# A 128-row product ahead of every score group of two unmasked attentions

## The chip, the cores and the metric

The kernel runs on one core of one Trainium2 chip. Its metric is device time in microseconds (us) for one whole execution. TensorE (PE) multiplies, VectorE (DVE) and ScalarE (ACT) read its results out of PSUM banks and work on them, GpSimd (POOL) helps, and SyncE (SP) issues transfers. Each engine runs its own list of instructions in order and meets the others at semaphores.

## The reference, cut to what matters

A four-layer network works on `x` (16 batches, 128 tokens, 256 channels) with a context of 128 tokens per batch. Each layer is a cross attention and then a feed-forward block:

```
x = x + tanh(g_xattn[0]) * xattn0(ln(x), ctx, pos)    # 32 heads of 8, rotary, no mask
x = x + tanh(g_ffn[0])   * ffn0(ln(x))                # quantised
x = x + tanh(g_xattn[1]) * xattn1(ln(x), ctx, mask)   # 16 heads of 128
x = x + tanh(g_ffn[1])   * ffn1(ln(x))                # holds a causal attention: 16 heads of 16
x = x + tanh(g_xattn[2]) * xattn2(ln(x), ctx)         # 16 heads of 128
x = x + tanh(g_ffn[2])   * ffn2(ln(x))
x = x + tanh(g_xattn[3]) * xattn3(ln(x), ctx)         # 16 heads of 16, two key segments ("dca")
x = x + tanh(g_ffn[3])   * moe(ln(x))
```

Attention is softmax(q k / sqrt(d)) v for each head. The causal one sets the scores of later tokens to a huge negative number; the rotary and the dca attention have no mask.

## The kernel before

The program is a row of blocks, one after the other. `small_attention` builds three of them: "rope" (layer 0), "causal" (inside layer 1's feed-forward block) and "dca" (layer 3). The change touches this function alone.

Work is done batch by batch. The heads of a batch fall into `NS` groups of four heads: 8 groups in rope, 4 in causal and in dca. One group's scores fill one PSUM bank, [128, 4 heads x 128]. Each group is computed twice: `score` makes query-by-key scores, of which DVE takes the row maximum (L853), and `score_t` makes them again with keys and queries swapped and the maximum subtracted, for ACT to exponentiate (L972, or L984 and L985 in rope). Then `av` multiplies the result by the values (L693 in rope, L688 elsewhere).

The inner length of a score product is short: the head size three times over, as each operand is held in a high and a low part, so 24 rows in rope and 48 in causal and dca, with 2 to 4 more rows in `score_t`. Each head's rows start at a multiple of `SL` = 4 * HD partitions, 32 in rope and 64 in the others. Of group u it is `j = u % PER` that picks this start, so that neighbouring groups stand on different partitions of the array.

The order is written out by hand. A period has NS slots (u = 0 to NS-1), and a table `OFF` says in which slot a stage of which group falls. In a slot an engine takes the stages in the order of `STAGES`: on PE `turn_max`, `score` of group u, `score_t` of group u-1 (its offset is NS+1), `av` of an older group, `turn`, `turn_out`, `out_`, `value`, `project`. On DVE the order is `attended`, `add`, `score`, `split`, `pad_max`, `vsplit`, `heads`. `turn` (L612) and `turn_max` (L629) are transposes, `project` (L572 with L558 or L560) and `value` make the query, key and value of a coming batch, `turn_out` and `out_` (L710, L724) finish an old one.

What PE waits for: `score` for `s_max`, DVE's maximum two groups back (one back in dca, which has one bank for it); `score_t` for `p_exp` two groups back; `project` for `qk_pad`, the end of DVE's `heads` of the batch before; the `av` of the first group of a batch for `o_tok`, the end of DVE's `attended` of the batch before.

Only the causal attention starts a bank with another product: L644 and L662 multiply the 128x128 identity by the mask, in bf16, with all 128 rows and 512 columns, and the score products then add to it (`start=not causal`).

Of the kernel before, what the change touches and what calls it, by code (L numbers as in the profile page):

```python
# [78 lines left out]
def build(nc, x_in, ctxT_in, pos_in, mrow_in, mcol_in, gates_in, weights, wo_in, modb_in, experts_in, out):  # L79
    with ExitStack() as ctx:  # L80
# [96 lines left out]
        def begin(turns, **per):  # L177

            for name, n in per.items():
                named[name].begin(n, turns)  # L180
# [178 lines left out]
        def small_attention(s, tg, NH, HD, kind, MODT=None):  # L359
# [12 lines left out]
            seg, causal = kind == "dca", kind == "causal"  # L372
# [18 lines left out]
            LOOP0 = 3  # L391
            LOOPS = (BATCH + FIRSTP - LOOP0) // 3
            S_BANK = (0, 0) if seg else (0, 1)
            begin(BATCH, copied=1, ctx_loaded=0 if causal else 16 * len(segs), qk_ps=1, v_ps=1, qk_pad=1, qkT_ps=4,
                  qkT_sb=4, v_sb=1, s_ps=NS, s_max=NS, m_pad=1, mT_ps=2, mT_sb=2, st_ps=NS, p_exp=NS, p_two=NS * parts, p_three=NS * parts, v_one=int(parts), av_ps=NS,
                  o_tok=1, oT_ps=1, oT_sb=1, out_ps=1, x_done=1, rstd_in=2 * seg, rstd_out=2 * seg,
# [4 lines left out]
            with nc.Block() as block:  # L401
# [143 lines left out]
                def _(pe):  # L545
# [86 lines left out]
                    def score(b, u, r):  # L632
                        j, half = u % PER, u // PER
                        if u == 0:
                            pe.wait_ge(qkT_sb.sem, qkT_sb.at(b, 4))

                        d = 1 if seg else 2
                        if u >= d:
                            pe.wait_ge(s_max.sem, s_max.at(b, u - d + 1))
                        elif not (isinstance(b, int) and b == 0):  # L640
                            pe.wait_ge(s_max.sem, s_max.at(b - 1, NS + u - d + 1))
                        bank = PS[S_BANK[u % 2]]
                        if causal:
                            pe.matmul(bank[:, :].rearrange("p (h c) -> p h c", h=4), IDENTB[:, :],  # L644
                                      CAUSAL[:, 0, :].unsqueeze(1).broadcast_to([P, 4, P]), start=True, stop=False,
                                      skip_group_check=True)
                        rows = slice(SL * j, SL * j + MR)
                        for c in range(4):
                            ins = pe.matmul(bank[:, c * P:(c + 1) * P], qT[rows, r, 4 * half + c, :],  # L649
                                            kT[rows, r, 4 * half + c, :], start=not causal, stop=True, skip_group_check=True)  # L650
                        ins.then_inc(s_ps.sem, 1)

                    def score_t(b, u, r):
                        j, half = u % PER, u // PER
                        pe.wait_ge(mT_sb.sem, mT_sb.at(b, half + 1))
                        if u >= 2:
                            pe.wait_ge(p_exp.sem, p_exp.at(b, u - 1))
                        elif not (isinstance(b, int) and b == 0):
                            pe.wait_ge(p_exp.sem, p_exp.at(b - 1, NS + u - 1))
                        bank = PS[2 + u % 2]  # L660
                        if causal:
                            pe.matmul(bank[:, :].rearrange("p (h c) -> p h c", h=4), IDENTB[:, :],  # L662
                                      CAUSAL[:, 1, :].unsqueeze(1).broadcast_to([P, 4, P]), start=True, stop=False,
                                      skip_group_check=True)
                        rows = slice(SL * j, SL * j + MR + NM)
                        for c in range(4):
                            ins = pe.matmul(bank[:, c * P:(c + 1) * P], kT[rows, r, 4 * half + c, :],  # L667
                                            qM[rows, r, 4 * half + c, :], start=not causal, stop=True, skip_group_check=True)
                        ins.then_inc(st_ps.sem, 1)
# [57 lines left out]
                    def mod(b, n, r):  # L727
# [3 lines left out]
                        for c in range(KD):  # L731
                            ins = pe.matmul(PS[7][0:MODK, 0:TOK], a[:, c, :], aT[:, c, :], start=(c == 0), stop=(c == KD - 1))
                        ins.then_inc(q_ps.sem, 1)

                    run(pe, dict(score=score, score_t=score_t, av=av, turn=turn, turn_max=turn_max, turn_out=turn_out,
                                 out=out_, mod=mod, value=value, project=project))

                @block.vector
                def _(dve):
# [105 lines left out]
                    def score(b, u, r):  # L845
                        ch = chain[0]
                        j, half = u % PER, u // PER
                        dve.wait_ge(s_ps.sem, s_ps.at(b, u + 1))
                        S = PS[S_BANK[u % 2]][:, :].rearrange("p (h c) -> p h c", h=4)
                        for a, (lo, hi) in enumerate(segs):  # L850
# [1040 lines left out]
        def modulation(first):  # L1891
# [7 lines left out]
        program = [  # L1899
            lambda: norm_block(1, first=True),  # L1900
            lambda: small_attention(0, 0, 32, 8, "rope"),
            lambda: norm_block(2, "quant"),
            lambda: quant_block(1, 4),
            lambda: norm_block(3),
            lambda: big_attention(2, 1, "mask"),
            lambda: norm_block(4, "rms", 5),
            lambda: small_attention(3, None, 16, 16, "causal", MODT=modulation(True)),
            lambda: ffn_block(3, "mod", 1, 5, MODT=modulation(False)),
            lambda: norm_block(5),
            lambda: big_attention(4, 2, "rms"),  # L1910
            lambda: norm_block(6),
            lambda: ffn_block(5, "plain", 1, 6),
            lambda: norm_block(7),
            lambda: small_attention(6, 3, 16, 16, "dca"),
            lambda: norm_block(None),
            lambda: router_block(7, 7),
# [113 lines left out]
```

## Time and profile before

| what | value |
|---|---|
| time, median of 3 runs | 3740.66 us (3739.06 to 3742.12) |
| the profiled execution | 3742.22 us, of which the trace spans 3740.4 us |
| PE busy | 3148.2 us, 84% |
| DVE busy | 2078.7 us, 56% |
| ACT, POOL busy | 1218.3 us, 859.0 us |
| mean granted PE clock | 0.847 of full speed |

The page gives a row of 40 slices of 93.5 us each, in tenths, of which two matter here:

```profile
PE   5777764499998699999799899887588869999999
PEclk7566656699999787879899999988677669999999
```

The rope attention is in slices 1 to 6, the causal one in slices 14 to 18, dca in slices 29 to 33. In the first and the last of these PE is busy some seven tenths and its clock is granted for six or seven tenths. In the large attentions and feed-forward blocks both are at nine.

How to read the rows further down: a row of the timeline is a start, a duration, the engine, the line, what is written from what, the shape, and how many instructions were merged. "24*128" is the part of the array that is used, rows times columns. A bracket is idle time before the row and who ended it. The clock is told as a share of 2.4 GHz: 0.50 is 1.2 GHz.

### The profile page before, as it was taken

Reading aid. Unit: us, or ns where it says so; the run is one execution under the profiler, and the core shown is the slowest. Engines: PE = TensorE matmul, PEld = TensorE weight load, DVE = VectorE, ACT = ScalarE, POOL = GpSimd, SP = SyncE. Lnnn points to the kernel's source line nnn. Section 1 sums busy time; section 2 is a strip of 40 time slices with the busy share of each in tenths; the row PEclk is TensorE's granted clock in tenths of the full one; section 3 lists DMA queues with packets and bytes.
Section 4 is the critical chain, followed back from the end, with each engine's and each line's share of the span. In section 5 each row is a group of like instructions: output and inputs, shape, how many; then the busy total and the mean of one; then the engine's idle time right before and its main releaser. Section 6 shows DMA issues by size and latency. Waiting matters only on the chain. (4 is left out here: it accounts for less than half of the span.)

```text
span 3740.4 us, 56125 instructions
## 1 busy us (share of the span) xinstructions
PE 3148.2 (84%) x19986; PEld 2562.4 (69%) x19986; DVE 2078.7 (56%) x4451; ACT 1218.3 (33%) x2067; POOL 859.0 (23%) x639
## 2 busy tenths in 40 slices
PE   5777764499998699999799899887588869999999
PEld 4666652288887577778466666677466758888888
DVE  5777777532324422236555565556677446666666
ACT  2444432234442222322355555421132212222221
POOL 2333330011111000011233333231333113222231
PEclk7566656699999787879899999988677669999999
DMA  1000000100001000000100000001000000000000
GB/s 60 4 4 4 3 35 0 72 4 3 3 0 45 0 1 0 1 4 1 59 2 1 3 1 1 18 6 36 4 4 3 2 17 35 17 17 34 17 0 23
DMA packets 13337, 50.75 MB, mean 14 GB/s; under 512 B 5953, under 2 KB 9025, under 8 KB 9874
## 3 DMA queue, kind: packets, MB, share of 16 engines
q1 hardware_dynamic: 13202, 48.90, 3.6%
q8 instruction: 91, 1.49, 0.2%
q14 instruction: 44, 0.36, 0.0%
HBM read 46.80 MB, written 2.10 MB: 13 GB/s over the span
## 5 line engine op out<-in xcount | busy, mean ns | idle before, releaser
L1485 PE MATMUL PS<-XHI,WHI 128*128 128x512 f32 x896 | 355.5, 397 | 34.1 <-POOL WLO L1563 32.0
L1554 ACT ACTIVATE H<-PS 128x512 f32<-128x512 f32 x224 | 134.2, 599 | 746.6 <-PE PS L1485 746.6
L1485 PE MATMUL PS<-XHI,WLO 128*128 128x512 f32 x896 | 353.3, 394 | 0.0
L1485 PE MATMUL PS<-XLO,WHI 128*128 128x512 f32 x896 | 350.7, 391 | 0.0
L853 DVE TENSOR_REDUCE nmax<-PS 128x4 f32<-128x512 f32 (+1 forms) x320 | 180.8, 582 | 299.6 <-PE PS L649 292.1
L1602 DVE TENSOR_TENSOR H<-H,PS 128x512 f32<-128x512 f32 x224 | 154.0, 687 | 310.6 <-ACT H L1554 308.1
L1569 POOL TENSOR_TENSOR XLO<-XNT,XHI 128x1024 fp32r<-128x1024 f32 x59 | 150.4, 2549 | 657.8 <-ACT XHI L1531 657.8
L1607 DVE TENSOR_TENSOR HLO<-H,HHI 128x512 fp32r<-128x512 f32 x224 | 261.6, 1168 | 7.7
L1501 PE MATMUL PS<-WLO,HHI 128*128 128x256 f32 x896 | 253.5, 283 | 0.0
L1501 PE MATMUL PS<-WHI,HLO 128*128 128x256 f32 x896 | 253.4, 283 | 0.0
L1501 PE MATMUL PS<-WHI,HHI 128*128 128x256 f32 x896 | 253.1, 283 | 0.0
L1077 POOL TENSOR_TENSOR PR<-PR,STAT 128x512 f32<-128x512 f32 x128 | 133.3, 1041 | 509.6 <-DVE STAT L1270 509.6
L649 PEld LDWEIGHTS PS<-kT,qT 24*128 24x128 f32 (+1 forms) x1024 | 179.2, 246 | 103.7 <-issue 71.2
L1259 DVE TENSOR_REDUCE STAT<-PS 128x4 f32<-128x512 f32 x128 | 88.4, 691 | 284.1 <-PE PS L1165 284.1
L649 PE MATMUL PS<-kT,qT 24*128 24x128 f32 (+1 forms) x1024 | 220.4, 349 | 25.5 <-DVE nmax L853 25.4
L1198 PE MATMUL PS<-WO,QT 128*128 128x256 f32 x1024 | 240.1, 379 | 0.0
L667 PE MATMUL PS<-qM,kT 26*128 26x128 f32 (+2 forms) x1024 | 226.8, 356 | 0.0
L535 POOL TENSOR_TENSOR p<-pres,p 128x512 bf16<-128x512 f32 x128 | 148.7, 1162 | 327.2 <-DVE p L868 327.2
L1485 PEld LDWEIGHTS PS<-XHI,WHI 128*128 128x128 f32 x896 | 170.5, 190 | 67.1 <-POOL WLO L1563 20.3
L972 ACT ACTIVATE pT<-PS 128x512 f32<-128x512 f32 x128 | 76.5, 597 | 417.2 <-PE PS L688 413.5
L1198 PEld LDWEIGHTS PS<-WO,QT 128*128 128x128 f32 x1024 | 190.3, 190 | 23.5
L667 PEld LDWEIGHTS PS<-qM,kT 26*128 26x128 f32 (+2 forms) x1024 | 185.5, 253 | 22.3 <-issue 22.0
(262 smaller groups left out, 7122.4 us busy)
## 6 DMA issues: line engine op xcount, KB each, us to landing
WREG<-experts SPq DMA_DIRECT2D x8, 1536.0 KB, 6.1
WREG<-weights SPq DMA_DIRECT2D x4, 1536.0 KB, 8.1
WREG<-weights SPq DMA_DIRECT2D x2, 2129.0 KB, 10.6
WREG<-weights SPq DMA_DIRECT2D x2, 2048.5 KB, 9.6
WO<-wo SPq DMA_DIRECT2D x2, 2048.0 KB, 7.6
WREG<-weights SPq DMA_DIRECT2D x2, 1540.0 KB, 8.3
WREG<-weights SPq DMA_DIRECT2D x2, 1089.0 KB, 6.4
WREG<-weights SPq DMA_DIRECT2D x2, 1088.0 KB, 8.3
```

The source lines that it names most:

```text
L535: pool.tensor_tensor(p3[:, u % 4, :], pres[:, u % 2, :], p2[:, u % 4, :], ALU.subtract).then_inc(p_three.sem, 1)
L649: ins = pe.matmul(bank[:, c * P:(c + 1) * P], qT[rows, r, 4 * half + c, :], kT[rows, r, 4 * half + c, :], start=not causal, stop=True, ski ...
L667: ins = pe.matmul(bank[:, c * P:(c + 1) * P], kT[rows, r, 4 * half + c, :], qM[rows, r, 4 * half + c, :], start=not causal, stop=True, ski ...
L853: ins = dve.tensor_reduce(dst, S[:, :, lo:hi], AX, ALU.max, negate=True)
L1077: pool.tensor_tensor(pr, pr, psums[:, t % 2, :].unsqueeze(2).broadcast_to([P, 4, P]), ALU.mult).then_inc(p_norm.sem, 1)
L1198: ins = pe.matmul(PS[5][:, 0:DIM], OTS[:, t % 2, c * P:(c + 1) * P], wo[:, 4 * part + c, :], start=(part == 0 and c == 0), stop=(part == 3 ...
L1485: ins = pe.matmul(bank[:, :], gate_or_up(wt, a, which, k, f), xt[:, t % 2, k, :], start=(k == 0 and m == 0 and not (mod and which == 0)), ...
L1501: ins = pe.matmul(bank[:, b % 2 * DIM:(b % 2 + 1) * DIM], ht[:, n % 2, tok], down(wt, a, f), start=(f == 0 and b % 2 == 0 and m == 0), sto ...
L1554: act.activation(H[:, n % 2, :], PS[n % 2][:, :], ACT.Silu).then_inc(silu_done.sem, 1)
L1569: pool.tensor_tensor(XLO[:, t % 2, :, :], XNT[:, :, g * GT:(g + 1) * GT], XHI[:, t % 2, :, :].bitcast(F32), ALU.subtract).then_inc(x_lo.se ...
L1602: ch.link(dve.tensor_tensor(h, h, PS[2 + n % 2][:, :], ALU.mult))
L1607: dve.tensor_tensor(HLO[:, n % 2, :], h, HHI[:, n % 2, :].bitcast(F32), ALU.subtract).then_inc(h_done.sem, 1)
```

## The change

In the two unmasked attentions each group of scores now also has the mask's product in front of it, into the bank that the group is about to fill. The score products themselves keep `start=not causal`, which is true here, so each of them overwrites its part of the bank and the added product leaves nothing behind.

```
+            FULL_ROWS = not causal
...
                         bank = PS[S_BANK[u % 2]]
-                        if causal:
+                        if causal or FULL_ROWS:
                             pe.matmul(bank[:, :].rearrange("p (h c) -> p h c", h=4), IDENTB[:, :],
                                       CAUSAL[:, 0, :].unsqueeze(1).broadcast_to([P, 4, P]), start=True, stop=False,
                                       skip_group_check=True)
...
                         bank = PS[2 + u % 2]
-                        if causal:
+                        if causal or FULL_ROWS:
                             pe.matmul(bank[:, :].rearrange("p (h c) -> p h c", h=4), IDENTB[:, :],
                                       CAUSAL[:, 1, :].unsqueeze(1).broadcast_to([P, 4, P]), start=True, stop=False,
                                       skip_group_check=True)
```

The waits at the head of `score` and `score_t` now stand ahead of the added product. There are 16 * 8 * 2 = 256 added products in rope and 16 * 4 * 2 = 128 in dca, each with its own load of 128 columns of weights. Nothing is added on another engine. The line numbers of the changed kernel are 2 higher from here on.

On PE, in a slot of rope with a `turn` (L693 is `av`, L612 is `turn`), before:

```order
L693 MATMUL PS<-v_2,p_2 128x9 x24
L612 MATMUL PS<-IDENT,qp 128x128 x4
L649 MATMUL PS<-kT,qT 128x128 x4
L667 MATMUL PS<-qM,kT 128x128 x4
L693 MATMUL PS<-v_2,p_2 128x9 x24
```

and now:

```order
L695 MATMUL PS<-v_2,p_2 128x9 x24
L614 MATMUL PS<-IDENT,qp 128x128 x4
L646 MATMUL PS<-CAUSAL,IDENTB 128x512
L651 MATMUL PS<-kT,qT 128x128 x4
L664 MATMUL PS<-CAUSAL,IDENTB 128x512
L669 MATMUL PS<-qM,kT 128x128 x4
L695 MATMUL PS<-v_2,p_2 128x9 x24
```

The four products of `score` and the four of `score_t` stood next to each other; now the second added product stands between them.

On PE, in a slot of dca's loop (L629 is `turn_max`, L688 is `av`; register instructions set addresses), before:

```order
L629 MATMUL PS<-IDENT,qp 128x128 x4
L639 REGISTER_ALU
L649 MATMUL PS<-kT,qT 128x128 x4
L659 REGISTER_ALU
L667 MATMUL PS<-qM,kT 128x128 x4
L688 MATMUL PS<-vs,pT 128x34 x4
```

and now:

```order
L631 MATMUL PS<-IDENT,qp 128x128 x4
L643 REGISTER_ALU
L646 MATMUL PS<-CAUSAL,IDENTB 128x512
L651 MATMUL PS<-kT,qT 128x128 x4
L659 REGISTER_ALU
L664 MATMUL PS<-CAUSAL,IDENTB 128x512
L669 MATMUL PS<-qM,kT 128x128 x4
L690 MATMUL PS<-vs,pT 128x34 x4
```

The same happened here: one added product ahead of each half of the slot, and nothing else moved.

## Rows read from the trace of the kernel before

**Rows 1.** Windows of rope, causal, dca: stretch, length, busy of each engine, PE clock.

```profile
60.00:545.00 485.00, 369.00 (x4646) 308.62 (x4645) 363.91 (x771) 201.97 (x378) 162.36 (x152) 0.59 0.01 3
1270.00:1600.00 330.00, 317.39 (x1735) 251.46 (x1734) 93.36 (x235) 93.34 (x186) 4.83 (x12) 0.81 0.00 0
2660.00:3005.00 345.00, 281.88 (x1636) 231.56 (x1636) 220.88 (x684) 100.46 (x186) 94.92 (x53) 0.71 0.01 3
```

**Rows 2.** Timeline of PE in rope, where a period begins and ends.

```profile
233.16 0.78 PE L693 MATMUL PS<-v,p 128*128 128x9 bf16 x24 [5.36 <-DVE otok L920]
...
240.59 1.91 PE L724 MATMUL PS<-WREG,oT 128*128 128x256 f32 x4
...
249.04 0.61 PE L693 MATMUL PS<-v,p 128*128 128x9 bf16 x18
...
263.90 0.78 PE L693 MATMUL PS<-v,p 128*128 128x9 bf16 x24 [5.37 <-DVE otok L920]
...
477.96 0.78 PE L693 MATMUL PS<-v,p 128*128 128x9 bf16 x24 [5.28 <-DVE otok L920]
```

**Rows 3.** Windows: PE-led and DVE-led parts of rope's period, then causal.

```profile
203.90:216.00 12.10, 12.10 (x120) 10.18 (x120) 6.91 (x13) 6.25 (x12) 4.60 (x4) 0.50 0.01 3
249.20:263.90 14.70, 6.76 (x133) 5.83 (x131) 13.88 (x34) 5.68 (x11) 5.40 (x6) 0.67 0.02 6
1425.90:1442.30 16.40, 16.40 (x62) 13.20 (x61) 4.15 (x11) 2.95 (x5) 0.00 (x0) 0.51 0.00 0
```

**Rows 4.** Timeline of PE in rope: both score groups of a slot, low clock.

```profile
203.95 0.47 PE L649 MATMUL PS<-kT,qT 24*128 24x128 f32 x1
203.96 0.47 PE L667 MATMUL PS<-qM,kT 26*128 26x128 f32 x1
...
205.01 0.80 PE L693 MATMUL PS<-v,p 128*128 128x9 bf16 x24
```

**Rows 5.** The same, full clock.

```profile
219.49 0.33 PE L649 MATMUL PS<-kT,qT 24*128 24x128 f32 x1
...
220.09 0.76 PE L693 MATMUL PS<-v,p 128*128 128x9 bf16 x24
```

**Rows 6.** Timeline of PE in causal: both groups, full clock.

```profile
1401.84 0.38 PE L644 MATMUL PS<-CAUSAL,IDENTB 128*128 128x512 bf16 x1
1402.15 0.66 PE L649 MATMUL PS<-kT,qT 48*128 48x128 f32 x4
1402.74 0.39 PE L662 MATMUL PS<-CAUSAL,IDENTB 128*128 128x512 bf16 x1
1403.65 1.06 PE L688 MATMUL PS<-vs,pT 128*128 128x17 f32 x8
```

**Rows 7.** Timeline of PE in causal: low clock, up to the next projection.

```profile
1425.98 0.63 PE L644 MATMUL PS<-CAUSAL,IDENTB 128*128 128x512 bf16 x1
1426.55 1.11 PE L649 MATMUL PS<-kT,qT 48*128 48x128 f32 x4
1427.59 0.61 PE L662 MATMUL PS<-CAUSAL,IDENTB 128*128 128x512 bf16 x1
1429.18 1.89 PE L688 MATMUL PS<-vs,pT 128*128 128x17 f32 x8
...
1439.30 1.91 PE L572 MATMUL PS<-WREG,xs 128*128 128x256 f32 x4
```

**Rows 8.** Waits of dca: waiting, waited for, total us, times, longest.

```profile
PE PS L572 <- DVEq L843: 44.8, 11, 4.8
```

**Rows 9.** Windows of dca: eight even periods, then the tail.

```profile
2749.00:2912.00 163.00, 129.82 (x849) 105.76 (x849) 122.95 (x377) 50.36 (x96) 56.59 (x32) 0.80 0.02 4
2921.00:3003.00 82.00, 72.71 (x373) 62.40 (x373) 29.59 (x100) 22.68 (x42) 5.71 (x2) 0.60 0.00 1
```

**Rows 10.** Timeline of PE in dca: two projections, eight periods apart.

```profile
2748.66 2.08 PE L572 MATMUL PS<-WREG,xs 128*128 128x256 f32 x4 [4.38 <-DVEq L843]
...
2911.73 2.04 PE L572 MATMUL PS<-WREG,xs 128*128 128x256 f32 x4 [4.09 <-DVEq L843]
```

More of the change, by code:

```diff
@@ L393, in small_attention @@
             S_BANK = (0, 0) if seg else (0, 1)
+            FULL_ROWS = not causal
             begin(BATCH, copied=1, ctx_loaded=0 if causal else 16 * len(segs), qk_ps=1, v_ps=1, qk_pad=1, qkT_ps=4,
@@ L642, in score @@
                         bank = PS[S_BANK[u % 2]]
-                        if causal:
+                        if causal or FULL_ROWS:
                             pe.matmul(bank[:, :].rearrange("p (h c) -> p h c", h=4), IDENTB[:, :],
@@ L660, in score_t @@
                         bank = PS[2 + u % 2]
-                        if causal:
+                        if causal or FULL_ROWS:
                             pe.matmul(bank[:, :].rearrange("p (h c) -> p h c", h=4), IDENTB[:, :],
```

## The prediction

> **What bounds the kernel now.** I read the windows of the three small attentions first [rows 1]. Rope takes 485 us with PE busy for 369 and a granted clock of 0.59; dca takes 345 us with PE busy for 282 and 0.71; the causal one, which has the added product already, takes 330 us with PE busy for 317 and 0.81. So in the two that change neither PE nor DVE is full on average, and the question is which waits for which, and where.
>
> The timeline of rope gives the answer by its period. From one wait of the first `av` of a batch to the next are 30.7 us [rows 2]: the starts at 233.16 and 263.90, and eight periods to 477.96. The period has two parts. From 233.2 to 249.1 PE leads: it has no gaps, the clock is low until late in this part (0.50 in the window that shows it, PE busy for 12.10 of 12.10), and DVE is busy for 6.91 of these 12.10 us, so it waits for scores [rows 3]. In this part lie the slots u = 5, 6 and 7 and the first score group of u = 0. From 249.2 to 263.9 DVE leads: busy for 13.88 of 14.70, with PE busy for 6.76, and at the end PE stands for 5.37 us until DVE has written `otok` [rows 2, 3]. Work added to PE costs time in the first part and is free in the second, as long as 7.9 us of idle time last.
>
> Dca has a period of 20.4 us, eight of them between the projections at 2748.66 and 2911.73 [rows 10]. PE is busy for 129.82 us of them, 16.2 a period, at a clock of 0.80 [rows 9]. Its idle time, some 4.2 us a period, stands ahead of the projection, which waits for DVE's `heads`: 44.8 us in 11 waits [rows 8]. There is less cover here than the page's share of busy time suggests.
>
> **What one pair of score groups costs.** This is the term that carries the sum. Before, the four products of `score` and the four of `score_t` run side by side: they start at 203.95 and 203.96, on 24 and 26 rows of different parts of the array, and `av` begins at 205.01. That is 1.06 us for eight products at the low clock [rows 4], and 0.60 us at the full one, 219.49 to 220.09 [rows 5]. In the causal attention a 128-row product stands between the two groups. It uses all rows, so it can't start until the first group is through, and the second group can't start beside it. There the same slot reads product, group, product, group: 1401.84 to 1403.65, 1.81 us at the full clock [rows 6], and 1425.98 to 1429.18, 3.20 us at the low one [rows 7]. A pair therefore costs 1.21 us more at the full clock and 2.14 us more at the low one. Of the 2.14 the two products themselves are 0.57 each (1425.98 to 1426.55), 1.1 together; the rest is the lost overlap. That causal's groups have 48 rows where rope's have 24 should not matter: four products take 1.04 us at 48 rows (1426.55 to 1427.59 [rows 7]) and 1.06 us at 24 [rows 4], both at the low clock.
>
> The Trainium skill, TensorE: Matmul & The Clock Gate, section "Wait — 56ns, not 53.3ns?", gives 215.7 ns warm and 426.7 ns cold from the start of one 512-column product to the next. By that price alone a pair would grow by 0.43 or 0.85 us, and the sum below would come to a bit over a third of what it does, about +50 us. The rows say that this counts the product and misses what it separates.
>
> **Rope.** In the PE-led part three whole pairs (u = 5, 6, 7) stand at the low clock: 3 x 2.14 = 6.4 us. The first group of u = 0 is at full clock: its scores came after 0.60 us and now come after 0.31 + 0.59 = 0.90 (from the starts at 1401.84, 1402.15 and 1402.74 [rows 6]), 0.3 us more. Together +6.7 a period. Against it: the clock rises in this part once the long projections have run, late in u = 7. The added product of u = 7 stands right behind the four 256-column products of 240.59 [rows 2], and could make the rise come earlier in some periods. Where it does, the pair of u = 7 is 1.4 us cheaper (3.20 against 1.81) and what follows it as much again. I take this for four periods in ten, -1.1 on the mean, and so +5.6 a period.
>
> The DVE-led part: four pairs more on PE, 6.76 us of work plus 4 x 1.21 = 4.8 at full clock, 11.6, or plus 4 x 2.14 = 8.6 at the low one, 15.3, against 14.7. The clock there is 0.67, so it lies between, at about 14. I take nothing, and +1.5 a period for the upper bound. No other engine is given work, and the waits ahead of `score` are met here long before, so `split` on DVE and POOL and the exponentials on ACT see later data only by the 1 to 2 us that these idle times hold.
>
> There are 14 such periods (waits for `otok` from 77.5 on, every 30.7 us): 14 x 5.6 = 78 us. After 477.96 the last batches drain with PE in the lead at the low clock: four slots with a pair, 4 x 2.14 = 8.6, and eight with one group, 8 x 0.57 = 4.5; three first slots with one group, 1.7. Rope: +93 us. Bounds: below, the clock full throughout. Then the PE-led part, 15.9 + 6.7 = 22.6 at the low clock, shrinks as the pair does (3.20 to 1.81) except for `av`, which takes 0.80 and 0.76 us at either clock [rows 4, 5]: about 14.0, -1.9 a period, -27 in all. Above: no early rise and the DVE-led part overrun, 93 + 14 x 1.1 + 14 x 1.5 = +130.
>
> **Dca.** 16.2 us of PE work a period, at a clock of 0.80, which is six tenths of the time at the full and four tenths at the low level. Four pairs at that mixture are 4 x (0.6 x 1.21 + 0.4 x 2.14) = 6.3, so 22.5 us of work. The causal attention, which is bound by PE in this way, is busy for 96% of its time [rows 1], so the period becomes 23.4 us against 20.4: +3.0, the idle time ahead of the projection used up. Ten periods of this kind: +30. The first three have a wait of up to 4.8 us [rows 8] and single groups: +1. In the tail, 82 us at a clock of 0.60, PE is idle for 9.3 us [rows 9]; eleven pairs at mostly the low clock are 21 us, less the idle time: +12. Dca: +43. Bounds: with the clock full, 16.2 us shrink to 13.4 and with 4.8 more are 18.3, DVE's chain bounds, and the projection, now cold after its wait at 2.08 us [rows 10], would be faster by at most 1.5: -15. With a clock of 0.65, 18.3 us of work at full clock take 26.1, over 0.96 27.2: +68, and +88 with the tail.
>
> Sum: 93 + 43 = +136 us. The profiled execution took 3742.2 us, 1.6 over the median of the runs: 3742.2 + 136 - 1.6 = 3877 us.
>
> **The rivals.**
> 1. The clock rises and pays for the products (faster). In causal it is granted at 0.81 against 0.59 and 0.71 [rows 1], and that is the case for it. PE would have to be at the full level through rope's PE-led part; it breaks even where 14.0 us of work fit 15.9, at a granted clock of about 0.84 there. Then -27 and -15: 3699 us. Against it: causal with these very products and PE busy for 16.40 of 16.40 us stayed at 0.51 from 1425.9 to 1442.3 [rows 3], and rose only behind its projection at 1439.30 [rows 7]; rope before shows the same with PE full at 0.50. Being busy does not raise the clock here, nor do two such products a slot. The Trainium skill, TensorE: Matmul & The Clock Gate, section "What's actually happening", says the default is throttled and how busy PE has been releases it. By that rule a PE without gaps would run at full speed, and this rival would win; both windows speak against it. 7%.
> 2. The rise comes early in every period of rope, and dca hides the rest. Rope is 14 x (6.7 - 2.8) + 15 = +70, dca +10: 3821 us. For it: dca has 4 us of idle time a period to lose first. Against: causal kept its stretches at the low clock. 15%.
> 3. The clock gets worse, since slots are longer and the full-row projections rarer: the upper bounds, +130 and +88, 3959 us. For it: the 0.50 of rope's PE-led part. 15%.
> 4. The products do not part the groups, or fill only idle time: no change, 3741 us. The 0.31 us between 1401.84 and 1402.15 [rows 6] speak against it. 3%.
>
> **How the numbers follow.** The forecast has 60% and gives 3877. The range goes from short of the second rival to the third: 3795 to 3960. A difference under 0.2%, 7.5 us, can't be told from no change. Faster by more: 7%, the first rival. Within: 2%, as the fourth rival can end a little above. Slower: 91%.
>
> **What the changed profile would show.** Right: in rope L651 and L669 no longer start together, the slot's pair takes 3.2 us at the low clock, the waits for `otok` of 5.4 us shrink to near nothing, the period is 34 to 38 us, and ACT and DVE are busy as long as before. In dca the wait of the projection falls from 4 us to under 1.5. Wrong: L651 beside L669 still; a granted clock of rope over 0.8; a period of rope of 31 us with PE fuller; the time won or lost outside the two blocks.

## The result, and the profile after

The changed kernel takes 3835.8 us, median of 4 runs (3827.83 to 3848.85), against 3739.86 us for the kernel before beside it: 1.026 times, with a 95% interval of 1.023 to 1.029. It is slower, as forecast, by 96 us where 136 were expected, and inside the range. The profiled execution took 3831.97 us, 90 us over that of before. Its page, first row PE's busy time, then the clock in 40 slices:

```profile
PE 3381.8 (88%) x20370; PEld 2686.1 (70%) x20370; DVE 2075.8 (54%) x4451; ACT 1215.3 (32%) x2067; POOL 857.3 (22%) x639
...
PEclk7665665679999888869899999989699759999999
```

PE is busy for 234 us more, and no other engine's busy time moved by more than 3 us. To see where the time went, the blocks are laid side by side by the first transpose of the block that follows. The timeline of PE before, behind rope, ahead of dca and behind dca:

```profile
570.82 5.74 PE L346 MATMUL PS<-IDENT,xn 128*128 128x128 f32 x32 [26.82 <-DVE xn L328]
...
2604.78 5.93 PE L346 MATMUL PS<-IDENT,xn 128*128 128x128 f32 x32 [13.07 <-DVE xn L293]
...
3016.45 3.89 PE L346 MATMUL PS<-IDENT,xn 128*128 128x128 f32 x17 [11.90 <-DVE xn L293]
```

The same three places after:

```profile
660.88 5.71 PE L346 MATMUL PS<-IDENT,xn 128*128 128x128 f32 x32 [26.83 <-DVE xn L328]
...
2692.05 5.59 PE L346 MATMUL PS<-IDENT,xn 128*128 128x128 f32 x32 [13.06 <-DVE xn L293]
...
3108.90 5.38 PE L346 MATMUL PS<-IDENT,xn 128*128 128x128 f32 x32 [11.89 <-DVE xn L293]
```

Rope costs +90.1 us, the blocks between -2.8, dca +5.2 (411.7 to 416.9), the rest -2.7: together the 89.8 us of the two spans. The forecast was +93 for rope and +43 for dca. So one block came out as worked out, and the other did not.

**Rope after.** The timeline of PE at the low clock, in the changed kernel (L646 and L664 are the added products):

```profile
228.48 0.64 PE L646 MATMUL PS<-CAUSAL,IDENTB 128*128 128x512 bf16 x1
229.04 1.11 PE L651 MATMUL PS<-kT,qT 24*128 24x128 f32 x4
230.09 0.61 PE L664 MATMUL PS<-CAUSAL,IDENTB 128*128 128x512 bf16 x1
230.62 1.11 PE L669 MATMUL PS<-qM,kT 26*128 26x128 f32 x4
231.67 0.80 PE L695 MATMUL PS<-v,p 128*128 128x9 bf16 x24
...
257.82 0.78 PE L695 MATMUL PS<-v,p 128*128 128x9 bf16 x24 [0.52 <-DVE otok L922]
...
295.41 0.78 PE L695 MATMUL PS<-v,p 128*128 128x9 bf16 x24 [0.52 <-DVE otok L922]
```

The pair takes 231.67 - 228.48 = 3.19 us where it took 1.06 [rows 4]; `score` and `score_t` no longer start together. The wait for `otok` is 0.52 us where it was 5.37 [rows 2]. This period lasts 37.6 us. Measured between its `turn_out` transposes, twelve periods of the block last 33.5 to 37.6 (30.1 to 31.4 before): six of them near 34.4, where the clock rises ahead of the score groups of u = 7, and five 37.6, where it rises behind the projection.

**Dca after.** Windows of the changed kernel over rope and dca, then dca's eight even periods and its tail; the columns are those of [rows 1]:

```profile
60.00:635.00 575.00, 561.71 (x4901) 415.52 (x4900) 359.95 (x772) 202.06 (x379) 161.63 (x152) 0.61 0.01 3
2747.00:3096.00 349.00, 326.79 (x1761) 252.33 (x1762) 220.83 (x683) 99.50 (x186) 93.97 (x53) 0.82 0.01 3
2834.00:2989.00 155.00, 148.02 (x912) 114.17 (x913) 123.03 (x377) 49.59 (x96) 56.31 (x32) 0.97 0.02 4
2989.00:3096.00 107.00, 102.00 (x438) 80.58 (x439) 36.68 (x124) 24.06 (x45) 5.81 (x2) 0.61 0.00 1
```

The timeline at the first and the last projection of the even periods:

```profile
2834.04 1.13 PE L574 MATMUL PS<-WREG,xs 128*128 128x256 f32 x4 [0.83 <-DVEq L845]
...
2989.02 1.10 PE L574 MATMUL PS<-WREG,xs 128*128 128x256 f32 x4 [0.41 <-DVEq L845]
```

and the waits of PE's projections within the even periods (us in total, times, longest):

```profile
PE PS L574 <- DVEq L845: 3.4, 6, 0.9
```

The even periods became shorter, (2989.02 - 2834.04) / 8 = 19.4 us against 20.4 [rows 10]: -8.1 us. (Both are means: one of the eight before lasted 23.5 us, at a clock of 0.53.) Their clock is 0.97 where it was 0.80 [rows 9], and the projection, 2.08 us long at the low clock before [rows 10], takes 1.13; its longest wait is 0.9 us. The tail, from the last projection to the next block, grew from 104.7 to 119.9 us, +15.2. The start of the block is 1.9 us shorter. That is the +5.2.

### The profile page after: what moved, and what is told of

Its sections match the earlier page's. It is cut to its first block and busy times, and to the rows that moved or that the text cites. A ratio compares the mean times of both kernels' runs of the same rounds, so it can differ in the third digit from the quotient of the medians.

```text
span 3830.2 us, 56893 instructions
## 1 busy us (share of the span) xinstructions
PE 3381.8 (88%) x20370; PEld 2686.1 (70%) x20370; DVE 2075.8 (54%) x4451; ACT 1215.3 (32%) x2067; POOL 857.3 (22%) x639
## 5 line engine op out<-in xcount | busy, mean ns | idle before, releaser
L1487 PEld LDWEIGHTS PS<-XHI,WHI 128*128 128x128 f32 x896 | 170.6, 190 | 67.0 <-POOL WLO L1565 20.4
L1200 PEld LDWEIGHTS PS<-WO,QT 128*128 128x128 f32 x1024 | 190.5, 190 | 23.4
```

Source lines behind the costliest of these rows:

```text
L1200: ins = pe.matmul(PS[5][:, 0:DIM], OTS[:, t % 2, c * P:(c + 1) * P], wo[:, 4 * part + c, :], start=(part == 0 and c == 0), stop=(part == 3 ...
L1487: ins = pe.matmul(bank[:, :], gate_or_up(wt, a, which, k, f), xt[:, t % 2, k, :], start=(k == 0 and m == 0 and not (mod and which == 0)), ...
```

## The experiments

Theory after the result: the added product costs by parting the two score groups; what it gives back in dca comes from the gap ahead of the projection, in which PE no longer stands idle. The rivals are named with each run. All medians are set against the kernel before on the same chip, run beside them (3736.5 to 3740.5 us).

**Rope alone, dca alone.** `FULL_ROWS = kind == "rope"` in the one, `kind == "dca"` in the other.

> The added products stand in the rope attention alone. By the two traces, rope's block lasts 90 us longer (its next block's first transpose moved from 570.82 to 660.88) and everything else is a few us. Theory A (all of the loss is rope's): 3740 + 88 = 3828 us, within 10 us of the changed kernel. Theory B (the loss is spread as I forecast, a third of it in dca): 3740 + 65 = 3805 us.

> The added products stand in the dca attention alone. By the traces of before and after, dca's even periods shrink from 20.4 to 19.4 us, its tail grows by 15 us, and dca as a whole by 6 us. Theory A: 3740 + 4 to 6 = 3745 us, the even periods of dca at a full clock and 19.4 us. Rival, that the full clock in dca hung on where rope's longer block put it: dca as forecast, +43, 3783 us, with a clock of 0.8 in the even periods.

Rope alone: 3862.8 us (3836.8 to 3869.0), ratio 1.030 (1.026 to 1.034), 27 us over the changed kernel itself. In the profiled execution all twelve periods of rope last 37.1 to 37.9 us; none has the early rise. Dca's block there lasts as long as before (411.7 us). Dca alone: 3737.2 us, ratio 0.9991 (0.9981 to 1.0000), block 410.7 us, periods as in the changed kernel. Dca alone costs nothing, near theory A, and the forecast for dca, +43, is out. But the time of rope alone lies above both theories. In its profiled execution rope's block grew by 109.5 us, 19 more than in the changed kernel, as no period is short; and another 16 us were lost behind dca, in the last block, which no edit touches. That block starts here in this kernel, whose trace spans 3866.2 us:

```profile
3125.97 6.25 PE L346 MATMUL PS<-IDENT,xn 128*128 128x128 f32 x29 [11.90 <-DVE xn L293]
```

It lasts 740.2 us, against 724.0 before and 721.3 in the changed kernel. So the loss that the edit makes is rope's, and its size is set by how many periods are short. What lengthened the last block stays open.

**A product ahead of score alone.** The second condition is `if causal:` again.

> In rope and dca the product stands ahead of score only, not of score_t, so that the two groups of a slot are neighbours again. Theory A (most of the price is the lost overlap of the two groups): a pair at the low clock costs 0.57 us for the product and 1.06 for the groups, 1.63 instead of 3.20; rope loses 30 us instead of 90, and dca loses nothing or gains up to 10 if one product is enough for its clock: 3755 to 3775 us. Rival (each product carries its own price, half of 2.14 us): rope +45, dca +3: 3788 us.

3742.9 us, ratio 1.0007 (0.9997 to 1.0016), 12 us under the lower end of theory A. The timeline of its PE in rope at the low clock:

```profile
238.68 0.63 PE L646 MATMUL PS<-CAUSAL,IDENTB 128*128 128x512 bf16 x1
239.25 0.47 PE L651 MATMUL PS<-kT,qT 24*128 24x128 f32 x1
239.26 0.47 PE L669 MATMUL PS<-qM,kT 26*128 26x128 f32 x1
...
240.31 0.24 PE L695 MATMUL PS<-v,p 128*128 128x9 bf16 x3
```

The groups start together again and the pair takes 1.63 us, as worked out. Halving the products took away 73% of the price of a pair (2.13 to 0.57). Rope loses 12.7 us, less than the 30 expected: its periods are 30.1 to 32.7 us; what makes it less was not tried. Dca gains 7.9 us, but in another place: its even periods stay at 20.5 us and the wait ahead of the projection at 3.4 to 3.9, while the tail falls to 96.4 us. A window of that tail in this kernel:

```profile
2925.00:3008.00 83.00, 70.93 (x419) 58.53 (x419) 36.04 (x124) 23.22 (x44) 5.81 (x2) 0.73 0.00 1
```

A clock of 0.73 against 0.60 before [rows 9] and 0.61 with both products.

**The same columns on fewer rows.**

```
+                        part = slice(0, P) if causal else slice(SL * j, SL * j + MR)
...
-                            pe.matmul(..., IDENTB[:, :], CAUSAL[:, 0, :]...
+                            pe.matmul(..., IDENTB[part, :], CAUSAL[part, 0, :]...
```

> Both products are there, in the same places, with 512 columns, but each only on the rows of the group behind it (24 or 26 in rope, 48 or 52 in dca) instead of 128; it adds what it reads of the mask there, and the scores overwrite it. Theory A (all 128 rows make the product part the groups): product and group of score run beside product and group of score_t, a pair takes 1.6 us at the low clock, rope +28, 3765 to 3775 us. Rival (any product between them parts them, by order alone): pair 3.2 us, rope +90, 3830 us. For the clock of dca: if the rows of the added product count, its even periods fall back to a clock of about 0.8 and 20 us or more; if columns alone count, they keep the full clock and 19.4 us or less.

3764.1 us (3754.3 to 3774.4), ratio 1.007 (1.004 to 1.010). Rope at the low clock in this kernel:

```profile
205.48 0.60 PE L647 MATMUL PS<-CAUSAL,IDENTB 24*128 24x512 bf16 x1
205.52 0.66 PE L652 MATMUL PS<-kT,qT 24*128 24x128 f32 x1
205.89 0.60 PE L666 MATMUL PS<-CAUSAL,IDENTB 26*128 26x512 bf16 x1
205.93 0.66 PE L671 MATMUL PS<-qM,kT 26*128 26x128 f32 x1
...
207.17 0.80 PE L697 MATMUL PS<-v,p 128*128 128x9 bf16 x24
```

The same products in the same order, on fewer rows, take 1.69 us for the pair instead of 3.19, and rope's block loses 14 us instead of 90 (in an execution of 3755.6 us; two of the four took 3773 and 3774). The rival, that any product between the groups parts them, falls: it is the 128 rows. This agrees with the Trainium skill, TensorE: Matmul & The Clock Gate, section "Part 3: Packing small matmuls — row/col tiling", by which small products on different row groups run at the same time. In dca the last eight periods ahead of the tail take 20.1 us each at a clock of 0.87, between both kernels; the wait ahead of most projections is still 2.8 to 3.3 us.

**Work in the gap instead of in the slots.** Rope: no product in any slot; ahead of the wait for `o_tok`, behind two waits that make PS[7] free, 12 products as in the mask's. Dca: the same into PS[5], ahead of the projection's wait for `qk_pad`.

```
+                                    for _f in range(12):
+                                        pe.matmul(PS[7][:, :].rearrange("p (h c) -> p h c", h=4), IDENTB[:, :],
+                                                  CAUSAL[:, 0, :].unsqueeze(1).broadcast_to([P, 4, P]), start=True, stop=True,
+                                                  skip_group_check=True)
                                 pe.wait_ge(o_tok.sem, o_tok.at(b - 1, 1))
```

> The kernel before, with no product ahead of any score group. Instead 12 of the same 128-row, 512-column products run in rope once a batch, into a free bank, where PE stands 5.4 us for otok; at the low clock 12 last 5.1 us, so they fit the gap. Theory A (the clock of the PE-led part hangs on what PE did before it): the clock is full when the part begins. If it holds through it, 15.9 us become about 12: 3740 - 50 = 3690 us; if it falls after some 7 us, as it did behind the projection, -2 to -2.5 a period: 3705 to 3712 us. Rival (the short rows of the part itself keep the clock low): 3740 us or a few more, the pairs of the part at 1.06 us as before.

> The kernel before, with no product ahead of any score group. Instead 12 of the same products run in dca once a batch, into a free bank, where PE stands 4.2 us ahead of the projection; 2.6 us at the full clock. Theory A (dca's even periods kept the full clock in the changed kernel because PE no longer stood idle ahead of the projection): the clock there is 0.95 or more instead of 0.80, the period 19.4 us or less instead of 20.4, the block 8 to 12 us shorter: 3728 to 3732 us. Rival (it was the full rows inside the slots that kept it): the clock stays at 0.80 to 0.85, the period at 20.4 us, 3740 us.

Rope: 3694.8 us (3683.5 to 3703.4), ratio 0.9895 (0.9878 to 0.9913). Timeline of PE at the filled gap:

```profile
211.71 5.09 PE L686 MATMUL PS<-CAUSAL,IDENTB 128*128 128x512 bf16 x12 [1.27 <-POOL p L535]
216.63 0.75 PE L702 MATMUL PS<-v,p 128*128 128x9 bf16 x24
```

and a window over the part that PE leads and the first slots behind it:

```profile
216.60:230.00 13.40, 13.06 (x223) 11.06 (x221) 11.24 (x24) 8.87 (x17) 5.13 (x5) 1.00 0.03 7
```

The part that ran at 0.50 [rows 3] runs at 1.00, and most periods last 25.4 to 27.3 us instead of 30.7. The clock held through the part, here and in the eleven other even periods, so the first of theory A's two cases is the right one; the rival falls.

Dca: 3723.1 us, ratio 0.9965 (0.9952 to 0.9978). Timeline of PE at a projection:

```profile
2779.76 2.76 PE L570 MATMUL PS<-CAUSAL,IDENTB 128*128 128x512 bf16 x12 [0.70 <-ACT kT L958]
2782.36 1.03 PE L578 MATMUL PS<-WREG,xs 128*128 128x256 f32 x4
```

and a window over eight even periods:

```profile
2740.00:2903.00 163.00, 145.85 (x989) 107.50 (x990) 131.02 (x405) 51.29 (x99) 56.50 (x33) 0.94 0.02 4
```

No score group has a product here, yet the clock is 0.94, the projection takes 1.03 to 1.13 us, and the period is 19.2 us. So products in the slots are not needed for a high clock in dca. With one product a slot the gap stayed, and so did the clock of 0.83.

Where the clock falls can be read from the kernel before. Windows inside one of dca's gaps (PE stands from 2764.49 to 2768.63), then in rope ahead of its gap and in it (from 258.5 to 263.9):

```profile
2764.50:2766.30 1.80, 0.00 (x0) 0.00 (x0) 1.73 (x5) 0.63 (x2) 0.65 (x2) 1.00 0.00 0
2766.50:2768.60 2.10, 0.00 (x0) 0.00 (x0) 1.82 (x7) 0.00 (x0) 0.00 (x0) 0.50 0.00 0
...
250.00:254.00 4.00, 3.06 (x69) 2.57 (x68) 3.77 (x11) 1.95 (x4) 2.30 (x3) 1.00 0.01 4
254.40:258.40 4.00, 2.37 (x37) 2.03 (x35) 3.77 (x12) 1.09 (x2) 1.16 (x1) 0.50 0.00 0
258.50:263.90 5.40, 0.03 (x2) 0.03 (x2) 5.03 (x12) 1.80 (x4) 1.86 (x2) 0.50 0.00 0
```

In dca the clock falls inside the gap, and does so in every gap of the even periods. In rope it has fallen 4 us before the gap begins. That fits what the changed kernel shows: both gaps are all but gone in it, and dca's clock rose from 0.80 to 0.97 in the even periods, while rope's went from 0.59 to 0.61. It does not settle whether closing dca's gap is enough or the work that closes it must be on full rows, as no run closed that gap with anything else.

**Is it enough that PE is busy?** The same 12 products in rope's gap, on rows 0 to 23 alone.

> As e5_fill_rope, the same 12 products of 512 columns in the gap ahead of otok in rope, but on 24 rows of the array instead of 128, the number that rope's scores use. They keep PE busy for as long. Theory A (the clock answers to full-row work, not to PE being busy): the PE-led part stays at the low clock with pairs of 1.06 us, 3737 to 3745 us. Rival (a busy PE is enough): like e5_fill_rope, 3695 us.

3766.8 us (3749.7 to 3769.3), ratio 1.0065 (1.0045 to 1.0084). Timeline of PE in the gap:

```profile
262.69 5.29 PE L686 MATMUL PS<-CAUSAL,IDENTB 24*128 24x512 bf16 x12 [1.10 <-POOL p L535]
267.91 0.81 PE L702 MATMUL PS<-v,p 128*128 128x9 bf16 x24
268.58 1.09 PE L612 MATMUL PS<-IDENT,qp 128*128 128x128 f32 x4
```

and a window over ten periods:

```profile
190.00:500.00 310.00, 275.44 (x2989) 202.88 (x2985) 230.65 (x502) 125.44 (x236) 102.20 (x98) 0.59 0.01 3
```

PE is busy for as long, but the transposes behind the gap take 1.09 us, not 0.64: the clock is 0.59 over the periods, where the kernel before has 0.60 and full rows gave 0.75 in the same window. That decides for theory A in rope. The time lies above both expectations. The profiled execution spans 27 us more than that of before: 16 are rope's, whose `av` no longer waits for `otok`, so that the thin products reach past the gap; 14 lie in the block that holds the causal attention (below); the rest is 3 us shorter.

**Mixtures.** First dca with both products in the even periods and only the one ahead of `score` in the tail, rope untouched: `if causal or seg:` and `if causal or seg and not (isinstance(b, int) and b >= 9):`.

> Rope as before. Dca has both products in its even periods and only the one ahead of score in the last seven periods. By the blocks measured: even periods -8 us (changed kernel), tail -8 us (product ahead of score only) where both products made it +15. Theory: 3740 - 16 = 3724 us. Rival (the tail's gain came with the clock phase of that run): -8 to 0, 3732 to 3740 us.

3720.6 us, ratio 0.9957 (0.9943 to 0.9970), dca's block 393.6 us: -18, a little more than the two gains added. Then both blocks:

> The 12 full-row products in rope's gap (e5_fill_rope) and dca as in e6_dca_mix: both products in the even periods, only the one ahead of score in the tail. If the gains add: 3738 - 42 - 16 = 3680 us. Rival (the gains hang on where the periods fall against the clock's changes): 3690 to 3705 us.

> The 12 full-row products in both gaps (e5_fill_rope and e7_fill_dca), and in dca's last seven periods the product ahead of score for the last four batches; no other added product. Gap work keeps score and score_t side by side everywhere. If the gains add: 3738 - 42 - 14 - 5 to 8 = 3675 us. Rival (the product in the tail brings nothing next to the gap's): 3682 us, the tail of dca at 100 us or more as in e7_fill_dca.

Rope's gap work with this mixture in dca: 3671.9 us (3666.0 to 3681.6), ratio 0.9827 (0.9813 to 0.9841). Gap work in both, with the product ahead of `score` only for the last four batches: 3674.2 us (3671.6 to 3675.3), ratio 0.9830 (0.9817 to 0.9844). The gains add, and the two can't be told apart by their intervals. In the second, dca's tail is 97.8 us against 100.9 with the gap work alone. Both beat the kernel before by 1.7% and the changed one by 4.2 to 4.3%; the second scatters less.

## Why the prediction was right in sign and in rope, and missed in dca

- **Which part pays.** Right. Work added to rope's PE-led part cost time and the 5.37 us gap swallowed the rest: at most 0.52 us of it are left in the even periods.
- **The price of a pair.** Right: 3.19 us measured for 3.20, taken from the causal attention's rows. With narrow products the pair takes 1.69, so 1.50 us of the 2.13 come from the parting. The product's own price, 0.57 us, stood alone in the run with one product.
- **Rope's sum.** +90 for +93. Its two terms were right: a period without the early rise grew by 6.9 us for 6.7, one with it by 3.7 for 3.9. How many have it was a guess, four of ten, and that it came close is in part luck: it was six or seven of twelve in this execution and none in another kernel with the same rope code. With none the terms give 14 x 6.7 + 15 = +109, and that kernel's block grew by 109.5. The count of 14 has a slip: the wait at 77.5 is one of 1.10 us for `p`, and the long waits for `otok` start at 108.8. The twelve even periods grew by 60 us, what stands ahead of them by 11, and the drain by 18 for 15.
- **Dca's sum.** Wrong, and this is the step that failed: "Four pairs at that mixture". It priced the pairs, and the 16.2 us of work before them, at the clock of 0.80 that the kernel before had, as if the clock were fixed. That clock fell each time inside the idle 4 us ahead of a projection; with the added products the gap is at most 0.9 us, and the clock is 0.97. The even periods went from 20.4 to 19.4 us instead of 23.4. The bound below, 18.3 us of work a period at the full clock, was close to it: PE is busy for 148.02 / 8 = 18.5.
- **Dca's tail.** +15.2 for +12; there PE has no gap to fill.
- **Rival 1,** the clock rises and pays. It failed in rope and held in dca's even periods. It was weighed for both blocks at once and set aside by rows of rope and causal. Neither of those has dca's pattern, a clock that is full up to a gap and falls inside it.
- **Rival 2,** an early rise in every period of rope, and dca hides the rest, is the nearest to what happened: it gives 3821 us, 15 under the measured 3836, where the forecast is 41 above. Dca came at +5 for its +10, and half of rope's periods rose early. It was given 15%.
- **The rule that a busy PE releases the throttle** (Trainium skill, TensorE: Matmul & The Clock Gate, section "What's actually happening") stood against two windows in the prediction. The two gap runs in rope agree with those windows: 12 products on 128 rows raised the clock to 0.75 over ten periods, 12 as long on 24 rows left it at 0.59.

## What to carry to other kernels

Before putting a full-array product between short-row ones, look whether neighbouring short products start within 0.01 us of each other: if so, the price is that of the products and of the lost overlap, here 2.13 us where two products alone take 1.14. Where the clock is low behind an idle gap of PE, full-row work inside the gap was nearly free here and raised it; the same work in rope's slots cost 90 us. Look where the clock falls: if it falls inside a gap that the change will fill, do not price the stretch at the clock it had.

## What the runs showed of the hardware that was not expected

The block of the causal attention and its feed-forward part is the same code in every kernel here, yet it lasts 575.9 us in the profiled execution of before (between the first transposes at 1230.05 and 1805.99) and 589.7 and 590.0 us in those of the kernel with gap work in rope and the mixture in dca, and of the one with thin gap work. Its attention changes between stretches at the two clocks already before [rows 3]. The code doesn't decide between the two lengths: gap work in rope alone has the same program up to dca as the kernel with the mixture, and its block lasts 575.8 us. The four times of that kernel stand in two pairs, 3683 and 3688, then 3701 and 3703, which would fit it, but only one of them was profiled. So 14 us of a difference between two kernels need not be theirs. The 16 us of the last block in the run with rope alone are of the same kind.

Rope's clock stayed full for 12 us and more behind 4 to 5 us of full-row work, over slots that ran at 0.50 before. Why it holds there and not in the slots that DVE leads was not tried.
